# Moving a k transpose to another PSUM bank, and layer norms and quantisation to other steps, in an attention and FFN layer

### What does this kernel compute?

```
x = x + layernorm(attention(layernorm(x)))      # x: 8 batches x 512 tokens x 128
x = x + layernorm(ffn(layernorm(x)))

attention(x):                      # 16 heads of 64, 2 null keys in front
    xn = layernorm(x) * norm_g + norm_b
    q = l2norm(xn @ Wq) * q_scale;  k = l2norm(x @ Wk) * k_scale;  v = x @ Wv
    sim = q @ k.T * 8 - slope[head] * distance       # causal
    return softmax(sim) @ v @ Wout
ffn(x):                            # blocks of 32 values
    xd, wd = x and weight, each rounded to a 6-bit grid times a scale per block
    return xd @ wd.T + bias
```

### What does the change do?

The k turn goes from work bank 2 into ps_heads and to the front of the step, behind the q turn; there it waits until the heads of an earlier pair are scaled. Score chunk 2 goes from the end of the step to directly behind the sums, and the tiles close the step (in step 6 the turned xd stands ahead of the sums). The two halves of a pair share one exponential instruction, and the key bias that it added becomes two rows of the bias product. VectorE's layer norms and quantisation start a step earlier or are cut at other places, the scaling of the heads ends the step, and ScalarE copies more value tiles. GpSimd masks chunk 2 within its own step.

```diff
-MIDDLE = {..., 4: [("v1", 4)], 5: [("xT", 1)], 6: [("xd", 0)],
+MIDDLE = {..., 4: [("xT", 0)], 6: [("xd", 0)],
-LATE = {..., 4: [("xT", 0)], 6: [("f", 0)], 7: [("v0", 1)]}
-END = {0: [("v0", 4)]}
+LATE = {..., 4: [("xT", 1)], 6: [("f", 0)], 7: [("v0", 1)]}
+END = {0: [("v0", 4)], 3: [("v1", 4)]}
+def on_scalar(what, t):
+    return what in ("u0", "v0", "v1") and t > 0 and (what, t) != ("v0", 3)
...
 # ScalarE, exps
-                for half in range(2):
...
-                    act.activation(probs[v % 2][half][:, p0:p0 + CW[j]], ps_scores[:, k % 4, 0:CW[j]], ACT.Exp,
-                                   bias=key_bias[:, 2 * v + half:2 * v + half + 1]).then_inc(exped, 1)
+                act.activation(probs_sb[v % 2][:, :, p0:p0 + CW[j]], ps_scores[:, k % 4:k % 4 + 2, 0:CW[j]], ACT.Exp) \
+                    .then_inc(exped, 2)
...
 # TensorE
+            def heads_free(c, v):
+                if isinstance(c, Prologue) and v == PAIRS:
+                    pe.wait_ge(null_ready, 2)
+                elif isinstance(c, Prologue) or c.first and v < 4:
+                    pe.wait_ge(k_split, c.pair(v))
+                else:
+                    pe.wait_ge(headed, c.pair(v - 3))
...
             def weigh(c, u):
...
+                if c.ahead(u + 3):
+                    pe.wait_ge(k_split, k + 4)
...
             def body(c):
                 for u in STEPS:
                     if c.ahead(u + 1):
                         turn(c, "qT", u + 1)
+                    if c.ahead(u + 2):
+                        heads_free(c, u + 2)
+                        turn(c, "kT", u + 2)
                     if c.ahead(group_of(u)[1]):
...
                         project(c, u)
                     scores(c, u, 0)
                     scores(c, u, 1)
-                    if c.ahead(u + 2):
-                        turn(c, "kT", u + 2)
                     if c.behind(u - 1):
                         weigh(c, u - 1)
...
+                    if u == 6:
+                        fill(c, c.place(MIDDLE, u))
                     if c.behind(u - 1):
                         sums(c, u - 1)
...
-                    fill(c, c.place(MIDDLE, u))
+                    if not (c.last and u == PAIRS - 1):
+                        scores(c, u, 2)
+                    if u != 6:
+                        fill(c, c.place(MIDDLE, u))
...
                     fill(c, c.place(LATE, u))
                     fill(c, c.place(END, u))
-                    if not (c.last and u == PAIRS - 1):
-                        scores(c, u, 2)
...
 # VectorE, body
                 for u in STEPS:
-                    if c.behind(u - 2):
-                        finish_heads(c, u - 2)
                     if c.ahead(u + 1):
                         split_q(c, u + 1)
+                    if c.ahead(u + 2):
+                        split_k(c, u + 2)
                     if c.ahead(group_of(u)[1]):
                         reduce_squares(c, u)
                         normalise(c, u)
-                    if c.ahead(u + 2):
-                        split_k(c, u + 2)
                     if not c.last:
+                        if u == 0:
+                            prep_stats(c.b + 1)
                         if u == 1:
-                            prep_stats(c.b + 1)
+                            prep_xln(c.b + 1)
+                    if not c.first:
                         if u == 2:
-                            prep_xln(c.b + 1)
...
+                            finish_x1(c.b - 1)
                         if u == 3:
-                            finish_x1(c.b - 1)
-                        if u == 4:
                             start_xd(c.b - 1)
-                        if u == 5:
-                            quantise_round(N)
-                    evacuate(c, c.place(MIDDLE, u), True)
...
+                    if u == 4:
+                        quantise_step(width)
+                    if u == 5:
+                        quantise_round(width)
+                        quantise_ties(width)
+                    if u == 6:
+                        quantise_end(width, wd_ready if c.first else xd_ready)
+                    evacuate(c, c.place(MIDDLE, u))
                     evacuate(c, c.place(LATE, u))
-                    if not c.last and u == 2:
+                    evacuate(c, c.place(END, u))
+                    if not c.last and u == 1:
                         prep_xn(c.b + 1)
...
+                    if c.behind(u - 1):
+                        finish_heads(c, u - 1)
...
```

More of the change, by code:

```diff
@@ L37 @@
 GROUP = 16
-PAD = 2 * KT + (KT - 1) * (128 // GROUP - 1)
+KEY_ROW = 2 * KT + (KT - 1) * (128 // GROUP - 1)
+PAD = KEY_ROW + 2
 MAX_ROW = PAD
@@ L57 @@
 STEPS = range(PAIRS)
-MIDDLE = {0: [("v0", 2)], 1: [("y", 0)], 2: [("v1", 0)], 3: [("v1", 2)], 4: [("v1", 4)], 5: [("xT", 1)], 6: [("xd", 0)],
+MIDDLE = {0: [("v0", 2)], 1: [("y", 0)], 2: [("v1", 0)], 3: [("v1", 2)], 4: [("xT", 0)], 6: [("xd", 0)],
           7: [("v0", 0)]}
-LATE = {0: [("v0", 3)], 1: [("y", 1)], 2: [("v1", 1)], 3: [("v1", 3)], 4: [("xT", 0)], 6: [("f", 0)], 7: [("v0", 1)]}
-END = {0: [("v0", 4)]}
+LATE = {0: [("v0", 3)], 1: [("y", 1)], 2: [("v1", 1)], 3: [("v1", 3)], 4: [("xT", 1)], 6: [("f", 0)], 7: [("v0", 1)]}
+END = {0: [("v0", 4)], 3: [("v1", 4)]}
+def on_scalar(what, t):
+    return what in ("u0", "v0", "v1") and t > 0 and (what, t) != ("v0", 3)
 def slot(table, u, first, last):
@@ L104, in bank_uses @@
             a += [("tok", u)]
[L105 to L108, removed]
+        a += slot(MIDDLE, u, first, last) + slot(END, u, first, last)
+        b += slot(LATE, u, first, last)
         if u > 0 or not first:
@@ L111, in bank_uses @@
     return [a, b, c]
-USES_PRO = [[("xT", 1), ("tok", 5), ("kT", PAIRS + 1)],
+USES_PRO = [[("xT", 1), ("tok", 5)],
             [("xT", 0)],
-            [("kT", PAIRS), ("qT", PAIRS)]]
+            [("qT", PAIRS)]]
 USES_TAIL = [[], [("xd", 0), ("f", 0)], [("sum", PAIRS - 1)]]
@@ L151, in late @@
     def late(self, u):
-        uses = [slot(LATE, s, self.first, self.last) + slot(END, s, self.first, self.last) for s in range(u)]
-        return self.start[1] + sum(len(x) for x in uses)
+        return self.start[1] + sum(len(slot(LATE, s, self.first, self.last)) for s in range(u))
     def n(self, *key):
@@ L215, in layer @@
     (x, norm_g, norm_b, wq, wkv, q_scale, k_scale, null_kv, wout, weight, bias,
-     c_ident, c_ones2, c_bias, c_krows, c_qrows, c_dist, c_slopes) = ins
+     c_ident, c_ones2, c_krows, c_qrows, c_dist, c_slopes) = ins
     maxima = nc.dram_tensor("maxima", (B * PAIRS, 2, N), F32, kind="Internal").ap()
@@ L236, in layer @@
         ones = sb("ones", [128, DH])
-        key_bias = sb("key_bias", [128, H])
         w_q, w_k, w_v = (split(n, [128, H * DH]) for n in ("w_q", "w_k", "w_v"))
@@ L270, in layer @@
         qn, kn = [sb(name, [128, TT, 256]) for name in ("qn", "kn")]
-        probs = [[sb(f"probs{s}{h}", [128, PW]) for h in range(2)] for s in range(2)]
+        probs_sb = [sb(f"probs{s}", [128, 2, PW]) for s in range(2)]
+        probs = [[t[:, h, :] for h in range(2)] for t in probs_sb]
         added = [[sb(f"added{s}{h}", [128, QN[1]]) for h in range(2)] for s in range(2)]
@@ L306, in layer @@
         q_high, k_high = sem("q_high"), sem("k_high")
+        k_turned, k_split = sem("k_turned"), sem("k_split")
         rows_set = sem("rows_set")
@@ L355, in if_large @@
             return flag
-        N_CONST, N_LATE, N_ROWS = 7, 4, 4
+        N_CONST, N_LATE, N_ROWS = 7, 3, 4
         HALF = [slice(0, DH), slice(DH, 128)]
@@ L382, in _ @@
             sp.dma_start(w_in[:, 2, :], wkv[:, 1024:2048]).then_inc(weights_in[2], 16)
-            sp.dma_start(key_bias[:], c_bias).then_inc(late_in, 16)
             sp.dma_start(wf_sb[:], weight).then_inc(late_in, 16)
@@ L526, in body @@
                 for u in STEPS:
-                    if c.behind(u - 1):
-                        mask(c, u - 1, 2)
-                        add_rest(c, u - 1)
                     mask(c, u, 0)
@@ L534, in body @@
                     add_first(c, u)
+                    mask(c, u, 2)
+                    add_rest(c, u)
             def tail(c):
-                mask(c, PAIRS - 1, 2)
-                add_rest(c, PAIRS - 1)
+                pass
             every_batch(pool, prologue, body, tail)
@@ L567, in exps @@
                 p0, v = PCOL[CHUNKS[j][0]], u % PAIRS
-                for half in range(2):
[L569 to L573, removed]
-                    act.activation(probs[v % 2][half][:, p0:p0 + CW[j]], ps_scores[:, k % 4, 0:CW[j]], ACT.Exp,
-                                   bias=key_bias[:, 2 * v + half:2 * v + half + 1]).then_inc(exped, 1)
+                k = (u * NC + j) * 2
+                act.wait_ge(scored, c.b * (PAIRS * 2 * NC) + k + 2)
+                if j == 0 and c.behind(u - 2):
+                    act.wait_ge(work_filled[TURN], c.n("sum", u - 2) + 1)
```

(98 more changed lines are left out.)

### What did one profiled run look like?

One profiled execution on the slowest core, in us unless ns is written; L12 is line 12 of the kernel. 1 busy time (PEld: TensorE's weight loads), 2 busy tenths in 40 slices (PEclk: granted clock), 3 DMA queues, 4 the chain that ended last, 5 costly groups with the idle time before them and its releaser, 6 DMA issues.

```text
span 850.5 us, 20168 instructions
## 1 busy us (share of the span) xinstructions
PE 750.3 (88%) x6547; PEld 547.1 (64%) x6547; DVE 572.3 (67%) x1107; ACT 488.1 (57%) x966; POOL 459.5 (54%) x1174
## 2 busy tenths in 40 slices
PE   4699999988999899998999889998899989998961
PEld 4476677666686566765677656866667666675541
DVE  6656753887548866588647876488755896458546
ACT  3466764665656656466656656466664666556520
POOL 4155663656555665366545656456654565556730
PEclk9689999999999999999999999999999999999985
DMA  8100000000100001000000001000010000000000
GB/s 189 38 2 13 1 2 2 1 2 2 39 0 0 0 1 38 0 0 0 26 12 0 0 0 38 0 0 0 0 38 0 0 0 1 26 2 1 1 26 12
DMA packets 16213, 10.96 MB, mean 13 GB/s; under 512 B 1630, under 2 KB 15454, under 8 KB 16072
## 3 DMA queue, kind: packets, MB, share of 16 engines
q1 hardware_dynamic: 15510, 8.67, 3.8%
q0 software_dynamic: 640, 1.61, 1.0%
HBM read 8.18 MB, written 2.10 MB: 12 GB/s over the span
## 4 chain that ended last, share of the span: by engine, by line
PE 49%; DVE 27%; issue 11%; ACT 10%; DVEq 1%; SPq 1%; POOL 1%; DMA 1%; ACTq 0%; POOLq 0%
PE ps_scores L806 13%; PE ps_work L859 7%; PE ps_work L752 6%; PE ps_work L754 4%; PE ps_work L753 4%; DVE k_lo L1137 4%; PE ps_work L844 4%; PE ps_heads L821 4%; ACT probs L574 4%; PE ps_work L833 3%; PE ps_work L831 2%; DVE tmp L1066 2%; DVE u_sb L1066 2%; DVE v_sb L1103 2%; DVE xln L1066 2%
## 5 line engine op out<-in xcount | busy, mean ns | idle before, releaser
L477 POOL TENSOR_SCALAR_AFFINE_SELECT probs<-probs 128x128 f32<-128x128 f32 (+1 forms) x512 | 143.4, 312 | 311.4 <-ACT probs L574 310.8
L574 ACT ACTIVATE probs<-ps_scores,key_bias 128x512 f32<-128x512 f32 (+2 forms) x384 | 215.8, 615 | 118.4 <-PE ps_scores L806 113.0
L501 POOL TENSOR_TENSOR added<-added,probs 128x258 f32<-128x258 f32 (+2 forms) x384 | 167.0, 442 | 20.1
L821 PE MATMUL ps_heads<-probs,v_sb 128*64 128x512 f32 (+4 forms) x1280 | 158.1, 391 | 0.4 <-POOL probs L477 0.4
L821 PEld LDWEIGHTS ps_heads<-probs,v_sb 128*64 128x64 f32 x1280 | 82.3, 137 | 81.8 <-issue 71.0
L491 POOL TENSOR_TENSOR added<-probs 128x386 f32<-128x386 f32 x128 | 112.5, 901 | 0.0
L597 ACT ACTIVATE r_s<-ps_work 128x512 f32<-128x512 f32 x64 | 38.3, 599 | 117.6 <-PE ps_work L833 117.6
L806 PE MATMUL ps_scores<-q_hi,k_hi 64*128 64x512 f32 (+4 forms) x640 | 105.0, 324 | 0.1
L1109 DVE TENSOR_REDUCE ss<-sq 128x16 f32<-128x1024 f32 x64 | 77.9, 1217 | 26.3 <-ACT sq L586 26.3
L806 PE MATMUL ps_scores<-q_lo,k_hi 64*128 64x512 f32 (+4 forms) x640 | 93.9, 289 | 0.0
L806 PE MATMUL ps_scores<-q_hi,k_lo 64*128 64x512 f32 (+4 forms) x640 | 93.8, 289 | 0.0
(11 more groups left out here) (142 smaller groups left out, 1451.2 us busy)
## 6 DMA issues: line engine op xcount, KB each, us to landing
x_in<-in_L_attn_x_dram SPq DMA_DIRECT2D x8, 256.0 KB, 3.0
x<-in_L_attn_x_dram SPq DMA_DIRECT2D x8, 256.0 KB, 3.0
out_dram<-g_s SPq DMA_DIRECT2D x8, 256.0 KB, 2.4
heads<-in_L_attn_Wkv_dram SPq DMA_DIRECT2D x2, 512.0 KB, 5.6
k_rows<-in_krows_dram POOLq DMA_DIRECT2D x2, 469.8 KB, 11.4
heads<-in_L_attn_Wq_dram SPq DMA_DIRECT2D x1, 512.0 KB, 8.1
wout_sb<-in_L_attn_Wout_dram SPq DMA_DIRECT2D x1, 512.0 KB, 6.9
k_rows<-in_krows_dram POOLq DMA_DIRECT2D x2, 156.6 KB, 7.2
```

What stands on the lines that cost most here:

```text
L477: last = pool.affine_select(out=tk, in_=tk, compare_op=ALU.is_ge, fill=0.0, base=0, pattern=[[1, width]], channel_multiplier=-1)
L501: pool.tensor_tensor(a[:, at:], a[:, at:], p[:, PCOL[kt]:PCOL[kt] + QN[kt]], ALU.add) \
L574: act.activation(probs[v % 2][half][:, p0:p0 + CW[j]], ps_scores[:, k % 4, 0:CW[j]], ACT.Exp, bias=key_bias[:, 2 * v + half:2 * v + half + ...
L821: mm = pe.matmul(ps_heads[HALF[half], Q0[kt]:], v_sb[:, kt, h0:h0 + DH], probs[u % 2][half][:, PCOL[kt]:PCOL[kt] + QN[kt]], start=(kt == 0 ...
```

### How long did it take before?

| what | value |
| --- | --- |
| median of 3 runs | 846.8 us (846.04 to 849.25) |
| the profiled execution: time, span | 852.11 us, 850.5 us |
| TensorE (PE) busy | 750.3 us, 88% of the span |
| VectorE (DVE) busy | 572.3 us, 67% |
| ScalarE (ACT) busy | 488.1 us, 57% |
| GpSimd (POOL) busy | 459.5 us, 54% |
| mean granted TensorE clock | 0.968 of full |

### What was predicted before the run?

TensorE, busy 91.96 of a 100.00 us batch, was taken to set the pace. About 12 us added less 4 to 5 removed gave plus 7 us a batch, 42 us over six loop batches: 889 us, range 856 to 912.

### Did it help?

Run time went up by 8.3%.

The changed kernel takes 919.63 us (median of 4 runs, 915.33 to 922.2) against 848.02 us (4 runs, 846.04 to 851.46): a ratio of 1.0835, 95% interval 1.0774 to 1.0895. It is slower, as forecast, and above the forecast range (856 to 912 us). The profiled execution has a span of 919.9 us, against 850.5 us before.

What follows compares the result with a forecast made beforehand.

Steps and rivals of the forecast that it cites:

- an order: TensorE's k turn, now near the step's front, needs the bank VectorE frees last in the step before; about 12 us a batch.
- the added waits: TensorE's stalls at the k turn until VectorE has scaled the heads: about 12 us a batch.
- the removed ones: TensorE's waits for row sums' bank (1.4 us), q's evacuation (1.2 us) and some value tiles: 4 to 5 us a batch.
- the net: Added less removed TensorE waits: plus 7 us a batch, 42 us in six loop batches.
- behind step 1: After the output projection VectorE needs about 5 us before the heads are scaled, against a 0.6 us q turn: 4.4 us stall.
- behind step 4: Step 4 takes both token tiles; ScalarE's stage, a second copy, VectorE, then the heads: about 3 us.
- behind steps 2, 5 and 6: Stalls of the k turn for the heads in these steps: 1 to 3 us each.
- the ends of the program: First and last batch, outside the six loop batches: little added time.
- the intended gain: TensorE waits that the change removes: first put at 3 to 5 us a batch, later 4 to 5.
- shorter waits on value tiles: TensorE's waits for value tiles get shorter; counted within the gain of 3 to 5 us a batch, no size of their own.
- other outcome: VectorE reaches the heads early enough in all steps but step 1, so removed waits outweigh the one stall: about 838 us.

### Why the prediction had the cause right and the size too low

**The main cause, shown.** The change put the transpose of k near the front of TensorE's step and into the PSUM bank of the weighted values. That bank is free only when VectorE has scaled the heads of an earlier pair, which VectorE did as the last thing of the step before. TensorE then waited there 13.3 us in each loop batch. With the transpose alone put back the kernel took 854.95 us instead of 919.63; with the transpose left where it was and only VectorE's scaling earlier in its order, 854.06 us; with the transpose moved alone in the kernel before, 981.92 us. Bank and place were always moved together, so their shares are not known.

**Right: that an order, not work, decides.** The prediction said that what the change adds is an order, and that the place of the scaling behind the statistics of y and the layer norm would stall TensorE. The Trainium skill states in "TensorE: Matmul & The Clock Gate", section "Architectural detail: the array is 16× 32×32, not 1× 128×128", that ScalarE and VectorE take their queues strictly in order. The trace agrees: the scaling, whose inputs were ready at 477.13 us, began at 487.47 us, behind 3.1 us of copy, statistics and normalisation.

**Right in sum by luck: the waits.** The prediction put the added waits at about 12 us a batch, the removed ones at 4 to 5 us (3 to 5 where it first counts them), and the net at 7 us. Measured: 15.2 us added (13.3 for the heads, 1.9 for the turned xd, which it did not have), all but 0.1 of the 8.0 us of old idle time gone, net 7.3 us. Both terms were some 3 us too small, and the two errors cancel. Step by step the waits for the heads were close. It put 4.4 us behind step 1, where 3.44 were measured, since standardising xn took 1.11 us and not the 2.15 us of xln, which stood in for it. It put about 3 us behind step 4, measured 2.78, and 1 to 3 us each behind steps 2, 5 and 6, measured 1.26, 2.73 and 2.71.

**Wrong, and the step that failed: TensorE's pace behind the waits.** The sum took every matmul at the duration that it had in the old trace, where the granted clock in the loop was 1.00; a change of pace had no term in it. With the new waits the clock of a batch is 0.94, and of one step 0.81; behind a wait of 2.78 us the projection started a matmul every 0.21 us instead of 0.12. TensorE's busy time rose by 3.2 us a batch for the same matmuls. That is not hidden behind other engines: VectorE's next piece of work waits for this projection through ScalarE's squares, for up to 2.2 us, and so the slow stretch pushes the next scaling back as well. With 20 useless transposes put into each of four waits a batch, the clock was 1.00, VectorE waited for the squares 1.1 us at most, and the kernel took 897.15 us, 22.5 us less, although the four waits were as long. That is 8 us above the forecast of 889 us and inside its range; with the lower clock, 10.4 us a batch and 65 us over six batches pass the upper end of the range.

The busy time hides a second term that the prediction did not have. The batch with the filled waits had about 89.0 us of useful TensorE work, by my estimate (97.77 us busy, less four times 2.18 us of fill). So the lower clock cost some 6.1 us of the 95.12 us, and the new order had made TensorE's own sequence some 2.9 us shorter than the 91.96 us of before. Why it is shorter is not shown. In all, 7.3 us of waits and 6.1 us of clock, less 2.9 us, make the 10.4 us.

The Trainium skill says in "TensorE: Matmul & The Clock Gate", Part 1, that "the default state is throttled, and activity releases the throttle". The trace agrees: 0.81 in a step between two waits, 1.00 in the batch where the waits were filled.

**Small: the ends of the program.** The prediction put little there. The first batch lost 4.4 us up to the start of the first output projection, with a wait of 3.94 us behind its step 1.

**Where the intended gain went.** With the transpose put back, the rest of the change gives 1.0108 (1.0071 to 1.0144) of the time before. TensorE's idle time in a batch is then the 8.0 us that it was before. The shorter waits on value tiles that the prediction counted on are not there: they take 2.0 us with and without this rest. The waits for the turned xn (1.3 us) and u (0.8 us) went, but a new one of 2.5 us came, for the quantised block, whose transpose now stands ahead of the row sums. What that rest would be worth without this wait was not tried. The prediction's other outcome, about 838 us if VectorE reaches the heads early in all steps but step 1, did not come either: with the scaling earlier in VectorE's order the kernel took 854.06 us, and TensorE still waited 2.73 us behind step 5 and 1.8 us for the quantised block.

### What carries over to other kernels?

When an instruction moves to the front of an engine's step, look up which engine frees its buffer, and where in that engine's program order the freeing stands: the wait is the gap between the two, and it can be read from the old trace before anything is built (4.3 us read, 4.33 us measured, where the transpose was moved alone). If the freeing is behind unrelated work, move the freeing first; here that alone gave back 66 of 72 us. The new waits here, four of 2.7 to 3.4 us a batch and two shorter ones for the heads, cost some 6 us a batch more (estimated above) by the lower clock behind them. When a change adds such waits, add a term for it, and don't take the durations of the matmuls from a trace in which the clock never fell.

### What was not expected of the hardware?

Filling a wait with useless transposes shortened the program by 22.5 us (919.63 to 897.15 us), the granted clock of the whole run going from 0.922 to 0.973. A wait did not always bring the clock down: behind 2.78 us of waiting the four transposes took 1.11 us, behind 2.71 us in step 7 they took 0.65 us and that step ran at 1.00. Nor did it fall at once: behind 3.44 us the transposes took 0.66 us, and the slow matmuls began 1.4 us later. In the kernel with the transpose moved alone even a wait of 1.41 us was followed by slow transposes (1.08 us), in a stretch with many waits.
